# Zero fills of a scratch matrix: two instead of six in the opening stage, the rest one per attention slot

### What is the reference?

```python
def _L0_gnn_ref(X, rows, cols, W_in, b_in, Wq, bq, Wk, bk, Wv, bv):   # N = 3125, DH = 16, NH = 8
    h = X @ W_in + b_in
    q = (h @ Wq + bq).reshape(N, DH, NH) * DH ** (-0.5)
    k = (h @ Wk + bk).reshape(N, DH, NH)
    v = (h @ Wv + bv).reshape(N, DH, NH)
    score = jnp.einsum('edh,edh->eh', q[rows], k[cols])
    m = jax.ops.segment_max(score, rows, num_segments=N)
    p = jnp.exp(score - m[rows])
    denom = jax.ops.segment_sum(p, rows, num_segments=N)
    attn = p / denom[rows]
    return jax.ops.segment_sum(attn[:, None, :] * v[cols], rows, num_segments=N).reshape(N, H)

# layer 1, ten times (A is the sparse matrix of edge weights):
    h = (1.0 - ALPHA) * segment_sum(edge_vals[:, None] * h[col], row) + ALPHA * x

    x = _layernorm(x + _L0_gnn_ref(...))
    x = _layernorm(x + _L1_gnn_ref(...))    # propagation
    x = _layernorm(x + _L2_gnn_ref(...))    # graph attention
    x = _layernorm(x + _L3_gnn_ref(...))    # tensor product of edges
```

### Which lines change?

The number of fills in the opening stage goes from six to two. Fills 2 to 5, which SyncE issued after the table stores of the first four quads, go to ScalarE's queue, and every fill there comes four slots later: fill n was issued in slot n-9 and is now issued in slot n-5. `scattered_by` takes the same constant: `late` goes from 18 to 22, which leaves the parts due at slots 1 to 17 as they were and adds part 6 at slot 21. What a part waits for is not changed.

```diff
-FIRST_FILLS, FILLS = 6, TN + 1
+FIRST_FILLS, FILLS = 2, TN + 1
 BESIDE_GATHERS, BESIDE_FINISH = 66, 10
```

### What does the profiler show before the change?

The page is one execution under the profiler, slowest core; times in us unless marked ns, Lnnn a source line. Parts: engine busy times, 40 slices in busy tenths (PEclk is TensorE's granted clock), DMA queues, the critical chain, the costliest instruction groups (busy, mean ns, idle before and its releaser), DMA issues. The chain is left out here.

```text
span 3738.3 us, 65236 instructions
## 1 busy us (share of the span) xinstructions
PE 3099.0 (83%) x17339; PEld 2155.7 (58%) x17339; DVE 1987.2 (53%) x6087; ACT 1130.6 (30%) x3628; POOL 1714.0 (46%) x1717
## 2 busy tenths in 40 slices
PE   5677777777669799999999999976677765999997
PEld 3566666666555355555555555544555543988887
DVE  5889999999830000000000000027999987777776
ACT  2334343343310000000000000037888864333333
POOL 3557777777577100000000000026777754777774
PEclk7766666666679899999999999997887777999999
DMA  9974444444248675575566558544333322555553
GB/s 312 347 235 114 119 117 115 120 114 120 61 146 283 229 279 182 197 290 194 194 243 244 183 204 293 182 145 104 76 76 77 77 55 99 137 138 138 140 137 102
DMA packets 300014, 618.47 MB, mean 165 GB/s; under 512 B 112824, under 2 KB 197614, under 8 KB 277691
## 3 DMA queue, kind: packets, MB, share of 16 engines
q1 hardware_dynamic: 206051, 415.99, 32.9%
q0 software_dynamic: 80480, 166.61, 16.7%
q10 hardware_dynamic: 13408, 35.06, 2.5%
HBM read 557.59 MB, written 59.88 MB: 165 GB/s over the span
## 5 line engine op out<-in xcount | busy, mean ns | idle before, releaser
L1541 PE MATMUL prop_p_h<-prop_ring,all_acc 128*128 128x448 f32 (+1 forms) x2534 | 962.4, 540 | 13.6 <-DMA prop_ring<-scratch_A 13.6
L1541 PEld LDWEIGHTS prop_p_h<-prop_ring,all_acc 128*128 128x128 f32 x2534 | 480.3, 191 | 476.8 <-issue 461.8
L1595 DVE SCALAR_TENSOR_TENSOR all_acc<-prop_p_h,all_acc 128x448 f32<-128x448 f32 (+1 forms) x70 | 43.0, 621 | 1164.2 <-PE prop_p_h L1541 1159.8
L389 POOL COPY fin_w_row<-all_ident 128x128 f32<-128x128 f32 x1 | 0.3, 288 | 1213.3 <-POOLq L66 1213.3
L1760 PE MATMUL tp_p_sum<-tp_pick,tp_msg 128*128 128x128 f32 x4160 | 491.6, 278 | 66.5 <-DVE tp_msg L1715 66.4
L1760 PEld LDWEIGHTS tp_p_sum<-tp_pick,tp_msg 128*128 128x128 f32 x4160 | 474.2, 193 | 84.3 <-issue 72.6
L965 POOL DMA_INDIRECT attn_gat<-scratch_kv_rows,all_index x416 | 412.1, 991 | 216.4 <-issue 166.5
L831 POOL DMA_INDIRECT scratch_A<-matrix_add,matrix_to x416 | 408.0, 981 | 172.8 <-issue 122.1
L1664 POOL DMA_INDIRECT tp_gat<-scratch_tp_rows,all_index x416 | 417.1, 1003 | 143.7 <-issue 101.8
L965 POOL DMA_INDIRECT gat_gat<-scratch_xw_rows,all_index x416 | 407.0, 978 | 147.2 <-issue 127.7
L1626 ACT COPY all_acc<-prop_p_t 128x512 f32<-128x512 f32 (+1 forms) x70 | 37.8, 540 | 1349.0 <-PE prop_p_t L1509 1349.0
(11 more groups left out here) (254 smaller groups left out, 4874.7 us busy)
## 6 DMA issues: line engine op xcount, KB each, us to landing
prop_ring<-scratch_A SPq DMA_DIRECT2D x162, 1600.0 KB, 8.0
scratch_A<-fill_zeros ACTq DMA_DIRECT2D x20, 1600.0 KB
prop_ring<-scratch_A SPq DMA_DIRECT2D x76, 400.0 KB, 5.8
attn_win<-scratch_q_rows SPq DMA_DIRECT2D x416, 64.0 KB
attn_key_row<-scratch_key SPq DMA_DIRECT2D x104, 256.0 KB, 4.1
scratch_A<-fill_zeros SPq DMA_DIRECT2D x5, 1600.0 KB
attn_gat<-scratch_kv_rows,all_index POOLq DMA_INDIRECT x416
scratch_A<-matrix_add,matrix_to POOLq DMA_INDIRECT x416
```

Source lines behind the costliest of these rows:

```text
L1541: last = nc.tensor.matmul(p_chunk[n], h[:, k, :], rows[:, a:z], start=k == 0, stop=ends)
L1595: nc.vector.scalar_tensor_tensor(ht[:, a:z], p_chunk[n], 1.0 - ALPHA, x01[:, a:z], ALU.mult, ALU.add).then_inc(evacuated, 1)
```

### How long did it take before?

| | |
|---|---|
| time, median of 3 runs | 3741.29 us (3739.74 to 3743.16) |
| profiled execution: its own time, its span | 3739.99 us, 3738.3 us |
| busy share of the span | PE 83%, DVE 53%, POOL 46%, ACT 30% |
| first and last message of attention on DVE | 87.6 and 1014.6 us |
| fills on SyncE's queue | 6, issued at 13.5 to 41.7 us |
| fills on ScalarE's queue | 20, issued at 64.8 to 242.7 us |

### What was expected?

The prediction took attention to be bound by VectorE. Stalls of 113 us, less 5 us in the opening stage and some 5 us in slots between stalls, gave net +103 us: 3843 us, range 3808 to 3872.

### What happened to the run time?

Slower: a run takes 2.3% more time than it did.

| | before | after |
|---|---|---|
| time, median of 4 runs | 3742.22 us | 3831.0 us (3829.65 to 3833.31) |
| ratio to before | | 1.0234, 95% interval 1.0222 to 1.0246 |
| span of the profiled execution | 3738.3 us | 3827.9 us |
| first product, last message of attention | 78.6, 1014.6 us | 71.6, 1107.7 us |

The page of the changed kernel: the fills on ScalarE's queue are now 24, and the group of GpSimd's scatters has more idle time ahead of it (308.1 us, before 172.8 us), while its busy time grew by only 10 us.

The account below looks back on a forecast made before the run.

Parts of the forecast that it names:

- The forecast's sum: Whole kernel: stalls of 113 us, less 5 us in the opening stage and some 5 us in slots, net +103 us.
- the stalls: Attention, VectorE waiting for gathers behind late fills, k = 1 to 5: 29 us first, then four of 21 us, 113 us.
- the gain in the slots: Attention, slots between stalls: they run nearer to the rate without fills, 4% faster, giving back some 5 us.
- the gain in the opening stage: Opening stage: VectorE waited 3.7 us for stores; with 6.4 MB of fills gone from the queue, 5 us allowed.
- The landing of a fill: Attention, later stalls: with the queue drained after a stall, a fill was estimated to take 9 us.
- Gather and landing: Attention, end of each stall: four gathers about as long as the scatters' 5.4 us, plus 2 to 3 us to land.
- The scatters: Attention, within each stall: four scatters on GpSimd between fill and gathers, 5.4 us.
- The first fill: Attention, first stall: took 21 us before in a full queue; with less behind it, should land in 15 to 18 us.
- the full queue: Attention, first stall: a full queue slows the first fill; later ones find it drained, so 29 us against 21 us.
- The other side: Attention: moved fills land in the slack of three slots of gathers, only the opening's gain stays, 3733 us; chance of faster 0.04.

### Why was the prediction right?

The forecast was 3843 us, from a stall at each of five scatter parts, less small gains in the opening stage and in the slots; measured were 3831 us, +88.8 us. The forecast's sum, +103 us, gives 3844 us on 3741.29 us. The mechanism came as forecast; the stalls and the gain in the slots were sized too large, the gain in the opening stage too small.

**The main cause, shown.** The kernel is 88.8 us slower because the one constant that moves fills to ScalarE's slots also issues each of them four slots later, while the scatter parts that need them still come due at slots 1, 5, 9, 13 and 17: part k is due at slot 4k-3, and its fill, issued in slot 4k-5 before, is now issued in slot 4k-1. GpSimd waits in order, and the gathers of the next slots stand behind the scatters. VectorE's waits for gathers went from 1.6 us to 103.4 us. With the same 24 fills beside attention but these scatters due four slots later the kernel took 3737.3 us, where the kernel before took 3747.3 us on the same chip, and the waits were 0.8 us. With the six fills left in the opening stage and only the other 20 issued four slots late it took 3847.1 us. So it is the lateness that costs. The move by itself costs less than it gives: four more slots with a fill cost about 2 us, and the opening gains 6 to 7 us.

**Five stalls, of the size of the chain.** The prediction had 29 us for the first and 21 us for each of the others, 113 us in all; measured were 28.0, 18.8, 18.9, 18.9 and 18.8 us, 103.4 us. Two terms were too large. The landing of a fill was put at 9 us for the four later stalls; it took 6.8 us (issued at 179.03, scatter at 185.82). Gather and landing were put at about 8 us and took 6.6 us. The scatters took 5.2 us (5.4 forecast). The forecast's own terms add up to some 22 us for a later stall, and it wrote 21 us; the 1 us that it dropped without a reason brought it nearer to what was measured, by luck. The first fill took 16.1 us, issued at 114.10, within the 15 to 18 us stated.

**The first one is longer by more than the fills' own backlog.** The prediction put it down to the full queue, that is to fills. In another run, with the six fills in the opening stage and no fill issued in slots -3 to 0, the fill that the first stall waits for still took 13.9 us (117.64 to 131.51). SyncE's last load of break rows (four DMAs of 512 KB) is issued close before, at 107.72 us there and at 104.08 us in the changed kernel. That these loads and the fills share the engines fits, but it was not tried alone. In the stall of the changed kernel the DMA engines deliver 392 GB/s up to 126 us and little after it; the scatter begins at 130.15 us (start:end, length, busy us and instructions of PE, PEld, DVE, ACT, POOL, granted clock, DMA share, GB/s):

```profile
122.00:126.00 4.00, 0.00 (x0) 0.00 (x0) 0.00 (x0) 0.00 (x0) 0.00 (x0) 0.50 0.99 392
126.00:130.00 4.00, 0.00 (x0) 0.00 (x0) 0.00 (x0) 0.00 (x0) 0.00 (x0) 0.50 0.17 70
130.00:142.00 12.00, 0.00 (x0) 0.00 (x0) 0.14 (x1) 0.00 (x0) 9.11 (x10) 0.50 0.17 46
```

The Trainium skill, in the page "DMA: Bandwidth & Descriptors", section "Queues, rings and completion order", states that each DMA engine takes turns, packet by packet, between the queues that have work for it. The rows agree as far as they go: a fill in company took 16.1 us and one with little beside it 6.8 us.

**The opening gains.** Forecast were 5 us. The first product runs 7.0 us earlier (71.6 against 78.6 us). VectorE no longer waits for stores of the table rows (3.7 us before, none after). A third wait ahead of the same rows, of 3.35 us, is gone as well; the forecast counted only the 3.7 us, and for this one the profile names nothing ("issue"; the kernel before):

```profile
43.36 1.95 DVE L278 TENSOR_TENSOR begin_rows<-begin_p_rows,begin_b_qkv 128x384 f32<-128x384 f32 x4 [3.35 <-issue]
```

The three make 7.0 us, and the attention stage's first VectorE instructions are 6.7 us earlier (57.79 against 64.51 us for the same copy). With the stalls taken out, by scatters due four slots later, the kernel took 3737.3 us against 3747.3 us, and its first product ran 6.1 us earlier than in the kernel before.

**Given back by slots without fills: too large.** Some 5 us were expected, since slots run faster where no fill is under way. From first product to last message, less the waits for gathers, the kernel before takes 934.4 us and the changed one 932.7 us: 1.7 us. That the two rates differ was read rightly: in the kernel before, a slot takes 9.47 us while fills are under way (products of slots 9 to 19) and 8.99 us after them (19 to 33). What the forecast left out is that the changed kernel has four more slots with a fill. In the kernel with these scatters four slots later, where no stall covers it, the products of slots 19 and 23 are 37.82 us apart beside fills, where they are 35.87 us apart without fills in the kernel before: 1.95 us. And with the number of fills unchanged, 20 of them issued four slots late, the slots gave back 5.7 us (934.4 to 928.7 us). The slower slots wait ahead of VectorE's sums into the accumulator (line 1183): 11.8 us in 16 waits from 88 to 250 us, 4.5 us in 17 waits from 250 to 412 us in the kernel before. The profile names no releaser for them, so how a fill makes a slot longer stays open. GpSimd's scatters also change their spacing where the fills end; they come more densely from there on, and no run changed that alone.

**The sum.** -7.0 us to the first product, +101.8 us of waits, -1.7 us in the slots and -3.5 us behind the last message (2723.7 against 2720.2 us) give +89.6 us of span. The last of these terms has no cause to be told: the kernel before's own runs lie 8.7 us apart (3739.74 to 3748.42 us), and the same stretch is 2725.8 to 2728.3 us in the four other kernels, on another chip. The forecast's sum was 13 us higher: it had 11 us more of stalls (113 us, where the waits grew by 101.8 us) and nothing for the last term, and it took off 10 us of gains where first product and slots gave 8.7 us.

**The other side.** That the moved fills land in the gathers' slack was given 3733 us as its time. It is what happens once the scatters are moved along: 3737.3 us on a chip where the kernel before takes 3747.3 us. Nothing in the change moves them, so it did not happen here.

### What carries over to other kernels?

When a producer's schedule moves, look up every consumer that is written against it as a fixed number of slots, and write the two positions down (here, for part k: needed in slot 4k-3, issued in slot 4k-1). GpSimd issues in order, so its wait held all that stood behind it, here gathers that had nothing to do with the fills. The size is then a chain that the trace prices: the transfer, the work ahead in the queue and the held work, less one slot time for each slot by which the consumer is moved back. Here the later stalls were 18.9, 9.0 to 9.7 and 0.6 to 2.4 us for 0, 1 and 2 slots. A DMA share that fell (0.94 to 0.64) together with idle engines pointed to order here, not to bandwidth.

### What did the runs show of the hardware?

- Zero writes beside attention have a small price: while a fill of 1.6 MB is issued in each slot, a slot takes 9.47 us, and 8.99 us after them (the kernel before); the scatters' spacing changes at the same place and was not tried alone. With 24 fills, 38 MB, beside attention, at a DMA share of 0.91 from 88 to 281 us, the four further slots cost about 2 us. Gathers issued three slots ahead (about 28 us) were waited for once there, for 0.8 us.
- GpSimd began one indirect DMA after another every 1.25 to 1.3 us. A part of four scatters and the gather of one slot, four more, took it 9.9 us, from 185.82 us on in the changed kernel, and the product began 1.9 us after the last of them.
- TensorE's granted clock is 0.50 in the stalls, its lower level of 1.2 GHz, where TensorE does nothing, and 0.61 over the stretch from 88 to 250 us instead of 0.66. The Trainium skill, in the page "TensorE: Matmul & The Clock Gate", part 1, states that an idle array falls to 1.2 GHz; the rows agree. No cost of it shows here: without its waits attention was 1.7 us shorter than before, not longer.
